# A graph network kernel: zero fill from the first stage on, a division on ScalarE, an early first strip, scatters spread anew

### Which function is being tuned?

```
xn   = layernorm(x)
mix  = xn; 4 times: mix += linear_attention(layernorm(mix)); mix += gelu_ffn(layernorm(mix))
msgs = softmax-weighted sum of V[src] over the edges of each dst, 4 heads of 64;
       V itself for a node without edges
gnn  = layernorm(msgs @ Wo + bo + xn) * gamma + beta                            (att_out)
x    = x + gnn + mix
x    = x + 2-of-16 experts(layernorm(x))
xn   = layernorm(x);  h = batch_norm(xn)
a_in  = segment_sum((h @ W_in  + b_in)[src]  * edge_weight,    dst)              (pair_sums)
a_out = segment_sum((h @ W_out + b_out)[dst] * edge_weight_n2, src)              (pair_sums)
x    = x + gates(a_in, a_out, h) + linear_attention(xn)
out  = x + gelu_ffn on the rows with the largest routing weights
```

### What does the change do?

- norm_x moves behind the allocation of ZERO. Its DVE program clears ZERO, and its SP program issues the fills 0 to 2 (FIRST = 3) behind the two loads of x. prepare_edges' SP program issues the fills 3 to 9 (EARLY = 10) and nothing else; all its loads move to the head of its ACT program. Layer 0 issues the fills 10 to 31.
- The scatters: layer 1 has 158 for 136, layer 2 156 for 150, att_nodes 148 for 130, att_out 20 for 42, route 14 for 20; experts places what then remains (up to its limit of 148), and batch_norm's 10 fall to 0.
- att_out: the product with the reciprocal moves from DVE to four ACT instructions of 128x64 a tile (one a head), which wait for the reciprocals (`s_rd`) and signal `s_own`. The bias becomes a matmul of a row of ones with it, into the same accumulation. `alt` has two buffers. The second DVE loop has two scalar_tensor_tensor and bn_stats for four instructions, and 27 steps.
- batch_norm: after the store of RES, with XN made and all scatters landed, SP loads strip 0 into RES and PART, and POOL adds the parts. pair_sums begins its loads and adds at strip 1. The code of both is in the new methods `load_strip` and `add_tables`.

```diff
-BESIDE = (32, 136, 150, 80)
+BESIDE = (32, 158, 156, 80)
-NODES = 130
+NODES = 148
-EARLY = 6
+FIRST, EARLY = 3, 10
@@ norm_x @@
                     sp.dma_start(X[0:TAIL, NT - 1, :], a["x"][(NT - 1) * P:N, :]).then_inc(s_in, 16)
+                    sp.wait_ge(s_set, 1)
+                    self.fill(sp, 0, FIRST)
                     dve.memset(X[:, NT - 1, :], 0.0).then_inc(z_tail, 1)
+                    dve.memset(self.ZERO[:, :], 0.0).then_inc(s_set, 1)
@@ prepare_edges @@
-                    for dst, x in ((DI, "dst"), (SI, "src"), (TI, "edge_type_64")):
...
-                    self.load_back(sp, 0)
-                    sp.wait_ge(s_set, 1)
-                    self.fill(sp, 0, EARLY)
+                    self.fill(sp, FIRST, EARLY)
                 def _(act):
+                    for dst, x in ((DI, "dst"), (SI, "src"), (TI, "edge_type_64")):
+                        act.dma_start(dst[0:EP, 0:EC], a[x].rearrange("(p e) -> p e", p=EP)).then_inc(s_in, 16)
...
+                    self.load_front(act, 0)
+                    self.load_back(act, 0)
@@ att_out @@
-                    self.place_pairs(pool, 42)
+                    self.place_pairs(pool, 20)
-                            need(dve, s_tr, t - 1)
-                            need(dve, s_row, t)
-                            dve.tensor_tensor(heads(row[:, b, :]), parts[:, at(t), :, 0:HD].squeeze(1), rden[:, at(t), :].squeeze(1).unsqueeze(2).to_broadcast([P, HEADS, HD]), ALU.mult)
+                            need(dve, s_row, t - 1)
...
+                            dve.wait_ge(s_own, t + 1)
                             dve.tensor_tensor(row[:, b, :], row[:, b, :], alt[:, b, :], ALU.add).then_inc(s_row, 1)
-                            dve.tensor_tensor(ACC[:, at(t), 0:D], ACC[:, at(t), 0:D], vec[:, 0, :], ALU.add)
-                            dve.drain()
-                    for i in range(NT + 3):
+                    for i in range(NT + 2):
-                            dve.tensor_scalar(ACC[:, i, 0:D], ACC[:, i, 0:D], mean[:, i:i + 1], rstd[:, i:i + 1], ALU.subtract, ALU.mult)
+                            dve.scalar_tensor_tensor(out=ACC[:, i, 0:D], in0=ACC[:, i, 0:D], scalar=mean[:, i:i + 1], in1=vec[:, 1, :], op0=ALU.subtract, op1=ALU.mult)
-                            dve.tensor_tensor(ACC[:, i - 1, 0:D], ACC[:, i - 1, 0:D], vec[:, 1, :], ALU.mult)
-                            dve.tensor_tensor(RES[:, i - 2, :], RES[:, i - 2, :], ACC[:, i - 2, 0:D], ALU.add)
+                            dve.scalar_tensor_tensor(out=RES[:, i - 1, :], in0=ACC[:, i - 1, 0:D], scalar=rstd[:, i - 1:i], in1=RES[:, i - 1, :], op0=ALU.mult, op1=ALU.add)
+                    act.wait_ge(s_rd, 1)
+                    def own(t):
+                        need(act, s_tr, t - 1)
+                        for h in range(HEADS):
+                            last = act.activation(heads(row[:, t % 2, :])[:, h, :], parts[:, t, h, 0:HD], ACT.Copy, scale=rden[:, t, h:h + 1])
+                        last.then_inc(s_own, 1)
+                    own(0)
...
+                            if t + 1 < NT:
+                                own(t + 1)
                             act.wait_ge(s_tr, t + 1)
+                            pe.matmul(po[b][:, :], self.ones[0:1, :], vec[0:1, 0, :], start=True, stop=False)
@@ route @@
-                    self.place_pairs(pool, 20)
+                    self.place_pairs(pool, 14)
@@ batch_norm @@
                     sp.wait_ge(s_park, 16)
+                    sp.wait_ge(s_xn, NT)
+                    sp.wait_ge(s_land, 1)
+                    self.load_strip(sp, 0, self.RES)
                     self.wait_pairs(pool)
+                    pool.sem_inc(s_land, 1)
+                    self.add_tables(pool, 0, 0, self.RES)
+    def load_strip(self, sp, t, place):
+        PC = 2 * NP // 4
+        first, second = (x[t * P * NP:(t + 1) * P * NP, :].rearrange("(p d) c -> p (d c)", p=P) for x in self.pairs)
+        sp.dma_start(place[:, :, :].rearrange("p t d -> p (t d)"), first).then_inc(self.s_whole[t % 2], 16)
+        for q in range(4):
+            need(sp, self.s_sum, 4 * t + q - 1)
+            sp.dma_start(self.PART[:, q % 2, :], second[:, q * PC:(q + 1) * PC]).then_inc(self.s_part[q % 2], 16)
+    def add_tables(self, pool, t, j, place):
+        PC = 2 * NP // 4
+        strip = place[:, :, :].rearrange("p t d -> p (t d)")
+        pool.wait_ge(self.s_whole[0 if place is self.RES else 1], j * 16 + 16)
+        for q in range(4):
+            cols = slice(q * PC, (q + 1) * PC)
+            pool.wait_ge(self.s_part[q % 2], t * 32 + (q // 2 * 16 + 16))
+            pool.tensor_tensor(strip[:, cols], strip[:, cols], self.PART[:, q % 2, :], ALU.add).then_inc(self.s_sum, 1)
@@ pair_sums @@
-                    for t in range(NT):
+                    for t in range(1, NT):
```

More of the change, by code:

```diff
@@ L334, in norm_x @@
         nc, a, XN, RES = self.nc, self.a, self.XN, self.RES
-        z_tail, s_in, s_st, s_sd, s_xn = (self.sem(f"x_{x}") for x in ("z", "in", "st", "sd", "xn"))
+        z_tail, s_in, s_st, s_sd, s_xn, s_set = (self.sem(f"x_{x}") for x in ("z", "in", "st", "sd", "xn", "set"))
         with ExitStack() as c:
@@ L374, in prepare_edges @@
         n = self.sem
-        s_set, s_in, s_pin, s_io = (n(f"q_{x}") for x in ("set", "in", "pin", "io"))
+        s_in, s_pin, s_io = (n(f"q_{x}") for x in ("in", "pin", "io"))
         s_oh, s_hs, s_hd, s_rw, s_pd = (n(f"q_{x}") for x in ("oh", "hs", "hd", "rw", "pd"))
@@ L1346, in att_out @@
             none, rden = sb("none", [P, NT, HEADS]), sb("rden", [P, NT, HEADS])
-            row, alt, rowT = sb("rows", [P, 2, D]), sb("alt", [P, D]), sb("rowT", [P, 2, 2, P])
+            row, alt, rowT = sb("rows", [P, 2, D]), sb("alt", [P, 2, D]), sb("rowT", [P, 2, 2, P])
             st, mean, rstd = sb("stats", [P, NT, 6]), sb("mean", [P, NT]), sb("rstd", [P, NT])
@@ L1390, in step @@
                             b = r % 2
-                            need(dve, s_tr, t - 1)
-                            need(dve, s_row, t)
-                            dve.tensor_tensor(heads(row[:, b, :]), parts[:, at(t), :, 0:HD].squeeze(1), rden[:, at(t), :].squeeze(1).unsqueeze(2).to_broadcast([P, HEADS, HD]), ALU.mult)
-                            dve.tensor_tensor(heads(alt[:, :]), heads(VS[:, at(t), :].squeeze(1)), none[:, at(t), :].squeeze(1).unsqueeze(2).to_broadcast([P, HEADS, HD]), ALU.mult)
+                            need(dve, s_row, t - 1)
+                            dve.tensor_tensor(heads(alt[:, b, :]), heads(VS[:, at(t), :].squeeze(1)), none[:, at(t), :].squeeze(1).unsqueeze(2).to_broadcast([P, HEADS, HD]), ALU.mult)
                             dve.drain()
-                            dve.tensor_tensor(row[:, b, :], row[:, b, :], alt[:, :], ALU.add).then_inc(s_row, 1)
+                            dve.wait_ge(s_own, t + 1)
+                            dve.tensor_tensor(row[:, b, :], row[:, b, :], alt[:, b, :], ALU.add).then_inc(s_row, 1)
                         on, t, r = tile(i, u, 2, NU, NT)
@@ L1452, in step @@
                             need(pe, s_g, t - 1)
+                            pe.matmul(po[b][:, :], self.ones[0:1, :], vec[0:1, 0, :], start=True, stop=False)
                             for ch in range(2):
-                                last = pe.matmul(po[b][:, :], rowT[:, b, ch, :], W[:, ch, :], start=ch == 0, stop=ch == 1)
+                                last = pe.matmul(po[b][:, :], rowT[:, b, ch, :], W[:, ch, :], start=False, stop=ch == 1)
                             last.then_inc(s_mm, 1)
@@ L2397, in pair_sums @@
         s_set, s_park, s_in, s_add, s_tr, s_ev, s_om, s_out, s_ao = (n(f"w_{x}") for x in ("set", "park", "in", "add", "tr", "ev", "om", "out", "ao"))
-        s_x, s_c = ([n(f"w_{x}{i}") for i in range(2)] for x in "xc")
-        s_sum = n("w_sum")
-        PC = 2 * NP // 4
+        s_sum = self.s_sum
         NG = -(-NT // 2)
@@ L2429, in _ @@
                             sp.wait_ge(s_tr, NG * (t - 1))
[L2430 to L2434, removed]
+                        self.load_strip(sp, t, (RES, HB)[t % 2])
                     sp.wait_ge(s_in, NG * (NT - 1))
@@ L2443, in strip @@
                     def strip(t, j, b):
[L2444 to L2448, removed]
+                        if not isinstance(t, int) or t > 0:
+                            self.add_tables(pool, t, j, (RES, HB)[b])
                     both(pool, strip)
@@ L2830, in run @@
                 self.SG, self.SP = self.sb(cells, "SG", [P, LOW]), self.sb(cells, "SP", [P, LOW])
+                self.stage(self.norm_x)
                 self.stage(self.prepare_edges)
```

22 lines of the change are left out of this document (9 added, 13 removed).

### What does the profiler show before the change?

How to read it: one execution, slowest core, us unless ns; L and a number is a source line. 1 busy time by engine, 2 the same in 40 slices (tenths; PEclk the granted TensorE clock), 3 DMA queues, 4 the chain that set the end, 5 groups by cost and what they waited for, 6 DMA issues and landing times. The chain is left out here.

```text
span 5946.7 us, 71774 instructions
## 1 busy us (share of the span) xinstructions
PE 4376.5 (74%) x21021; PEld 3148.3 (53%) x21021; DVE 3528.7 (59%) x7109; ACT 2015.7 (34%) x6489; POOL 3165.7 (53%) x2064
## 2 busy tenths in 40 slices
PE   3778679888855666566666697329965899998988
PEld 3457457566533444444444475225632777776456
DVE  7786576776866777777777655721125444443345
ACT  0332332332314555555555597002211112221122
POOL 0023684886876666666666584867762443441000
PEclk9989889899886777777777799559987999999999
DMA  6999431423236666666662255139973555553000
GB/s 220 324 345 326 118 42 33 75 22 53 34 62 194 200 193 192 191 180 183 171 181 57 58 104 138 20 101 305 310 211 105 210 199 196 201 198 129 0 27 22
DMA packets 777812, 881.71 MB, mean 148 GB/s; under 512 B 393973, under 2 KB 647064, under 8 KB 773124
## 3 DMA queue, kind: packets, MB, share of 16 engines
q1 hardware_dynamic: 348356, 631.87, 31.5%
q0 software_dynamic: 417488, 236.13, 19.5%
q10 hardware_dynamic: 11632, 9.71, 0.5%
HBM read 682.43 MB, written 240.09 MB: 155 GB/s over the span
## 5 line engine op out<-in xcount | busy, mean ns | idle before, releaser
L740 POOL DMA_INDIRECT pairs<-REC,FARC x800 | 1663.5, 2079 | 731.5 <-DMA pairs<-REC,FARC 228.9
L1008 PE MATMUL a_pa<-a_VW,identf 128*128 128x260 f32 x1920 | 675.0, 507 | 273.4 <-issue 118.5
L910 POOL DMA_INDIRECT a_KV<-kv_tab,KEYS x600 | 609.2, 1015 | 346.6 <-issue 170.9
L1008 PEld LDWEIGHTS a_pa<-a_VW,identf 128*128 128x128 f32 x1920 | 453.5, 248 | 398.7 <-issue 148.7
L2464 DVE TENSOR_TENSOR AIN<-AIN,w_pin 128x512 f32<-128x512 f32 (+1 forms) x325 | 216.4, 666 | 427.0 <-PE w_pin L2503 421.4
L910 POOL DMA_INDIRECT XN<-kv_tab,KEYS x360 | 365.3, 1015 | 186.3 <-issue 103.3
L972 ACT ACTIVATE a_VW<-a_KV,a_VW 128x64 f32<-128x64 f32 x1800 | 447.0, 334 | 12.6 <-ACT a_VW L968 5.1
L1000 PE MATMUL a_pq<-a_rel,a_otT 64*128 64x64 bf16 x2880 | 193.6, 207 | 285.4 <-issue 285.1
L1000 PEld LDWEIGHTS a_pq<-a_rel,a_otT 64*128 64x128 bf16 x2880 | 142.2, 117 | 371.1 <-issue 370.7
L2511 PE MATMUL w_pout<-FIO,w_tT 128*128 128x256 f32 x1250 | 320.9, 381 | 4.2 <-ACT w_tT L2479 4.1
L2448 POOL TENSOR_TENSOR RES<-RES,REC 128x1600 f32<-128x1600 f32 x52 | 185.2, 3578 | 252.4 <-DMA REC<-pairs 252.0
(11 more groups left out here) (612 smaller groups left out, 9834.3 us busy)
## 6 DMA issues: line engine op xcount, KB each, us to landing
pairs<-ZERO SPq DMA_DIRECT2D x32, 5000.0 KB, 45.9
e_W<-in_L_ffn_w SPq DMA_DIRECT2D x192, 512.0 KB
REC<-pairs SPq DMA_DIRECT2D x100, 800.0 KB, 6.1
RES<-pairs SPq DMA_DIRECT2D x13, 3200.0 KB
HB<-pairs SPq DMA_DIRECT2D x12, 3200.0 KB
m_crow<-cell_tab SPq DMA_DIRECT2D x73, 488.3 KB
row_tab<-a_arow SPq DMA_DIRECT2D x240, 130.0 KB
n_AR<-row_tab SPq DMA_DIRECT2D x30, 1040.0 KB
```

Of the source, the lines that this page charges most:

```text
L740: pool.indirect_dma_start(self.pairs[half], bass.IndirectOffsetOnAxis(self.FARC[:, i:i + 1].bitcast(I32), 0), self.REC[:, i, 0:4].bitcast( ...
L910: pool.indirect_dma_start(KV[t % UB][:, j, :], None, self.kv_tab, bass.IndirectOffsetOnAxis(self.SIDX[:, t * ROW + j:t * ROW + j + 1], 0), ...
L1008: last = pe.matmul(sums[t % NA], self.identf[:, :], VW[:, t % NV, e, :, :], start=e == 0, stop=e == ROW - 1)
```

### What were the times without the change?

| | |
|---|---|
| median of 3 runs | 5939.01 us (5934.17 to 5943.86) |
| profiled execution | 5948.38 us, span 5946.7 us |
| mean granted TensorE clock | 0.855 |
| busy, share of the span | PE 74%, DVE 59%, ACT 34%, POOL 53% |

### What was predicted before the run?

No single engine: each barrier-ended stage lasts as long as its slowest engine. Fill -39, att_out -46, strip 0 -23, scatters +1 sum to -107 from 5948.4: 5841, less 9.4 for the median 5832; own range 5815 to 5848, stated 5808 to 5866.

### Did it help?

New time over old: 0.9865, so faster.

The changed kernel takes 5862.65 us (median of 4 runs, 5850.62 to 5864.31) against 5941.43 (4 runs): a ratio of 0.9865, 95% interval 0.9848 to 0.9882, 70 to 90 us less. Its own range (5815 to 5848) misses the time; the stated one (5808 to 5866), which takes in the rivals (a) to (c), holds it. The profiled execution has a span of 5862.6 us, 84.1 less than that of before.

| stage | before | after | difference | forecast |
|---|---|---|---|---|
| norm_x, prepare_edges | 166.8 | 169.5 | +2.7 | -0.5 |
| layer 0 | 442.6 | 420.9 | -21.7 | -23.4 |
| layer 1 | 428.3 | 423.5 | -4.8 | -14.8 |
| layers 2 and 3 | 611.9 | 614.0 | +2.1 | +1 |
| att_rows | 1561.1 | 1545.6 | -15.5 | 0 |

What follows compares the result with a forecast made beforehand.

Steps and rivals of the forecast that it cites:

- (a): Rival in att_out: PE at the low clock, or ACT, limits it, -20 instead of -46, so 5858; chance 0.10.
- (c): Rival: strip 1 fully takes strip 0's place and the collision costs 10; pair_sums gives 0, 5855; chance 0.05.
- The fill: Zero fill started earlier, from norm_x to layer 0, so barrier and cell waits shrink: -39 us, bounds -25 to -45.
- an issue on ACT isn't held up by SP's fills: Step for the loads moved to ACT's queue: they land before 70 us; cost 0, bound 10.
- The cover in prepare_edges: SP's seven fills there are issued by 150 to 160, under DVE's work until 166; without cover up to 10 us.
- POOL still ends some 10 us early: Step in layer 1: 22 more scatters take 54 us, yet POOL finishes before the layer's end.
- Rival (b): POOL ends layer 1, layer 2 or att_nodes: +7 to +25 us in all, about 5850; chance 0.10.
- att_out: DVE loses instructions and POOL places 22 scatters fewer, so the stage gains: -46 us, bounds -18 to -50.
- I take DVE as the limit: Step in att_out's first loop: PE gets the full clock, needing 1.8 us a tile; DVE's loop gains 13.
- ACT's multiplications: Four in att_out, 1.4 us a tile with ACT's copy by the row, under DVE; 1.9 by the skill's rule.
- Strip 0: Its loads and adds move from pair_sums to batch_norm; 27 of 33 us stay, net -23, bounds -12 to -30.
- The collision: In batch_norm POOL's four adds fall near DVE's chain: 0 to 14 us, 4 taken, nearer 7 by the skill.

Runs made afterwards that it cites:

- e7: Changed kernel with two fills fewer in prepare_edges (EARLY 8 for 10): that stage 117.9 us, DVE idle 9.73 us at the end of layer 0.
- e6: Changed kernel with the second pair table taking scatters from the 33rd on, not the 41st: layer 1 took 416.4 us.
- e3: Changed kernel with 8 scatters moved from layer 1 to att_out: layer 1 took 417.0 us, att_out 147.3.
- e11: Kernel before with only att_out's bias moved to PE as a one-row matmul: first loop 93.1 us against 76.4, stage 168.0.
- e1: Changed kernel with att_out's bias on PE as a 128-row identity matmul in place of one row: stage 120.4 us, loop 58.6.
- e2: Changed kernel with the bias added to XN by DVE ahead of att_out's loop, not on PE: ratio 0.9824, stage 119.4 us.
- e10: Changed kernel with the bias added by DVE in att_out's loop, not on PE, division still on ACT: stage 123.6 us, loop 63.6.
- e4: Changed kernel with strip 0 loaded and added in pair_sums again: pair_sums 884.0 us, batch_norm 90.8, together 974.8.
- e5: Kernel before, unedited, traced again: att_rows took 1550.4 us, DVE idled 20.06 us at the end of layer 0.
- e9: From e2: second table from the 33rd scatter, 8 att_out scatters left to experts, four fills in norm_x and six in prepare_edges: ratio 0.9781.
- e8: From e2: second table from the 33rd scatter, 8 att_out scatters left to experts, three fills in norm_x and five in prepare_edges: ratio 0.9812.

### Why was the prediction off by 31 us?

Of the three signs that the prediction named for being wrong, two came in the first trace (PE at 0.50, POOL last in layer 1) and the third (DVE waiting in prepare_edges) on the slower chip.

*The fill* was right in its mechanism and, in the first pair of traces, nearly in its size: the last issue at 559.5 for 561.5, layer 0 at -21.7 for -23.4, layer 1's cell waits (24.3 to 8.6 us in all) at -15.7 for -14.8. Missed was the price for the loads: DVE began on x 1.4 us later (at 17.62 for 16.24), the edge types made DVE wait 1.59, in sum +2.7 for -0.5. The step "an issue on ACT isn't held up by SP's fills" failed (71.5 us for 17 issues) and cost little only because nothing waited for ACT. The cover in prepare_edges held on the faster chips, in the first trace by 1.2 us (SP's last issue ended at 168.02, forecast for 150 to 160; DVE at 169.22); on the slower one DVE waited 6.2 to 8.8 us at the stage's end for SP's fills (e7), within the bound of 10 that was put on it.

*Scatters* was where a term failed: "POOL still ends some 10 us early" in layer 1. The pace of 2.47 us was read from the middle of the layer, and the slow start was put down to the last fills. It stayed when these had gone: 17.2 us of waits, because the first eight scatters all go into one table (e6). At the whole layer's 2.65 us 158 scatters take 418, and 8 of the 15 us won at its start were lost at its end (e3, e6). Rival (b), at its lower end.

*att_out* was the main error, the step "I take DVE as the limit". PE's load was worked out rightly (3.55 us a tile at the lower clock; 3.58 measured), and the outcome without a rise in the clock too (89 us for the loop, -20 to -24; measured 91.7 and -25.0). Wrong was the reason for the rise: a PE busy without a break had got the upper clock at the start of pair_sums, and so it would here. But it isn't the busy time that carries over: here two of six passes of 256 columns have one row. With these the clock never rose (after, e11), with 128 rows (e1) or without them (e2, e10) it did. The second loop gave 7 us where 5 was taken. Between the changed kernel's stage and e1's lie 26.8 us, more than the 21 by which this term fell short.

*ACT's multiplications* cost what the row said: 21.9 us for 83, 0.26 apiece. The Trainium skill (ScalarE: Activation LUTs, Rules for kernel authors) has a rule to leave multiplication to VectorE. It would have ruled out a move with which the loop is 13 us shorter (e10), where from 3725 to 3759 us DVE is busy for 30.25 of 34 us and ACT for 16.74.

*Strip 0* was right step by step: 27.5 in pair_sums (e4; 25.9 in the table) for 27, and strip 1 as the next limit but for the 0.8 us of `l_KV`. The collision cost 6.4 (e4) where 4 was taken; the table's 3.0 for batch_norm is smaller because the kernel before took 93.1 in its first trace and 91.0 and 90.8 in the others (e4). On this the trace agrees with the Trainium skill (SBUF — State Buffer, Who interferes with whom), by which such instructions exclude each other: the estimate worked out from it was nearer 7, and the rows show DVE's two-input instructions at 3.54 and 3.62 us beside POOL additions of 3.6, while the one-input reciprocal, which in e1 lies wholly beside such an addition, kept its 1.75.

att_rows adds -15.5 to the difference of the two traces by its own scatter (e5); without it the trace says 69 us. The ratio's interval, 70 to 90 us, doesn't settle which of the two is the change's; the sum by stages is the surer reading. The measured time lies within the stated range because that takes in the rivals, two of which came true, and not because the main account held.

### What carries over to other kernels?

A small matmul that takes a vector instruction's place is to be priced at the lower clock, and the trace read for whether the clock still rises: here a bias by 128 rows of the identity cost 1 us of the stage (e1 beside e2) and the same bias by one row 27 us more. A queue's pace is to be read over a whole stage, not over its best part, before the queue is filled up to the stage's edge. And a transfer that is begun earlier needs its successors in time too, or the hole only moves (e7); e9, which joins the three, has 0.9781, on the chip that favours the fill, and e8, with one fill fewer in norm_x and the hole of e7, 0.9812 on the other; the change itself has 0.9865.

### What did the runs show that was not expected?

PE's clock stayed at the lower of its two levels through 72 us in which PE was never idle, and rose in e1, which differs in one operand: 128 rows in place of one. One kernel's time differs by 0.7% between chips (5937 to 5979 us), more than any one part of this change is worth in the first pair of traces, and the fill's pace differs with it: the last issue of the changed fill ended at 558 us on one chip (e6) and at 591 to 597 on another (e1 to e4, e10). Its worth differs too: layer 0 is 21.7 us shorter in the first pair of traces, 14.2 in e6 beside e5 and 31.8 in e10 beside e11.
